# Counting one-hots with the edges innermost in pairs, in place of all sixteen

## The chip, the cores and the metric

The kernel runs on one core of a Trainium2 chip. The metric is the device time of one execution in microseconds, from the first instruction to the last and what lies around them; here the median of several runs. The engines named below are TensorE (PE in the rows, its weight loads PEld), VectorE (DVE), ScalarE (ACT), GpSimd (POOL) and SyncE (SP), which issues most of the DMAs.

## What is computed

A two-layer graph network over 12500 nodes and 200000 edges, 256 features a node. The first layer is an attention over the edges, summed at each edge's source node; the second a diffusion of 4 values a node along the edges; after each comes a residual and a layer norm:

```python
def _L0_gnn_ref(x, edge_index, edge_attr, ...):
    s, t = (edge_index[0], edge_index[1])
    ...
    compat = jnp.einsum('ehd,ehd->eh', qe, ke)
    attn = _segment_softmax(compat, s, n)
    msg = (v[t] * attn[..., None]).reshape(e, DIM)
    out = jax.ops.segment_sum(msg, s, num_segments=n)
...
edge_index = jnp.stack([src, dst])
x = _layernorm(x + _L0_gnn_ref(x, edge_index, edge_attr_18, ...))
x = _layernorm(x + _L1_gnn_ref(x, edge_index, ...))
```

The edges come in no order of their source. The kernel therefore sorts them first by blocks of 128 source nodes, and for that it has to know how many edges each source node has. That count is what this case is about: for each edge with source s, one is added at row s mod 128 and column s div 128 of a table of 128 x 98 numbers.

## The kernel before

The stages follow one another, each in a block of its own whose engines all come to its end before the next begins: constants (line 90), counting the edges (line 132), placing the nodes (line 250), sorting the edge records and projecting the nodes (line 312), then attention, its end, diffusion and finish. A stage's buffers are given back at its end.

Counting works on the source numbers laid out as 128 partitions x 98 chunks x 16 edge columns (P = 128, NCH = NB = 98, CT = 16). Before the loop VectorE cuts each number into its low 7 bits and the rest, both as bf16: `at_bf` (line 212) and `of_bf` (line 213), each 128 x 1568. `row_rep` holds the numbers 0 to 127, each sixteen times in a row (line 197).

The loop takes a chunk of 16 edge columns at a time; two chunks are written out in the code (h = 0 and 1), and `rounds` runs the pair 49 times. For chunk g VectorE makes two one-hot tables by comparison. `hot_p` (line 223) has for each partition 128 rows x 16 edges: row r, edge j is 1 where edge j's low part is r. `hot_b` (line 225) has 98 rows x 16 edges in the same way for the high part. Both lie with the sixteen edges innermost. TensorE then takes edge column j of both, for j = 0 to 15, and adds their product over the 128 partitions into `count_ps`, 128 x 98 in PSUM (line 238); column j of such a table is read with a step of 16 elements.

There are two slots of each table. VectorE waits at chunk g until the matmuls of chunk g-2 are done (`need(dve, counted, g - 1)`, line 222), TensorE waits until both tables of chunk g are there (`hot_ready`, line 236). A closing matmul with zeros (line 241) ends the accumulation; ScalarE copies the counts to SBUF (line 246), and the placing stage starts.

Beside the loop SyncE works off its own list: the rows of the bias, and 30 stores of blank records to DRAM (line 187), which have to be done before the stage ends.

Of the kernel before, what the change touches and what calls it, by code (L numbers as in the profile page):

```python
# [13 lines left out]
BF16 = mybir.dt.bfloat16  # L14
# [4 lines left out]
P = 128  # L19
# [4 lines left out]
NB = -(-N // P)  # L24
# [6 lines left out]
CT = 16  # L31
# [22 lines left out]
def need(engine, sem, count):  # L54

    if not (isinstance(count, int) and count <= 0):
        engine.wait_ge(sem, count)

def rounds(engine, n, body):  # L60

    body(0)
    with engine.Fori(1, n) as i:
        body(i)
# [55 lines left out]
def spread(ap, n):  # L120

    p, a = ap.shape
    return ap.unsqueeze(2).to_broadcast([p, a, n])

def over(ap, n):

    p, a = ap.shape
    return ap.unsqueeze(1).to_broadcast([p, n, a])

def count_edges(nc, k, c, src, dst, Wqkv, bqkv, w, bias_rows, ones_bf, e, rec_dram, counts):

    bias = k.sb("bias", [1, DH * 2 + DIM])

    bias_left = k.sb("bias_left", [1, DH * 2 + DIM])
    bias_parts = k.sb("bias_parts", [1, 3, DH * 2 + DIM], BF16)
    blank = k.sb("blank", [P, BLANK, REC])
    scratch = k.sb("scratch", [P, NCH * CT], I32)
    scratch2 = k.sb("scratch2", [P, NCH * CT], I32)  # L140
    at_bf = k.sb("at_bf", [P, NCH * CT], BF16)
    of_bf = k.sb("of_bf", [P, NCH * CT], BF16)
    row_rep = k.sb("row_rep", [P, P, CT], BF16)
    hot_p = k.sb("hot_p", [P, 2, P, CT], BF16)
    hot_b = k.sb("hot_b", [P, 2, NB, CT], BF16)
    count_ps = k.ps("count_ps", [P, NB])
    padded = k.sem("padded")
    weights_in = k.sem("weights_in")
    bias_step = k.sem("bias_step")
    bias_placed = k.sem("bias_placed")  # L150
    edges_in = k.sem("edges_in")
    blanks_out = k.sem("blanks_out")
    index_step = k.sem("index_step")
    hot_ready = k.sem("hot_ready")
    counted = k.sem("counted")
    all_counted = k.sem("all_counted")
    BLANKS = ST // BLANK

    with nc.Block() as block:
        @block.gpsimd  # L160
        def _(pool):

            nc.gpsimd.memset(e["src"][:, NCH - 1, :], -1).then_inc(padded, 1)
            nc.gpsimd.memset(e["dst"][:, NCH - 1, :], 0).then_inc(padded, 1)
            nc.gpsimd.memset(blank[:, :, :], 0.0).then_inc(padded, 1)
            pool.wait_ge(padded, 3)
            nc.gpsimd.memset(blank[:, :, LOC:LOC + 1], float(2 * P - 1)).then_inc(padded, 1)
            nc.gpsimd.memset(blank[:, :, DST:DST + 1].bitcast(I32), NB * P - 1).then_inc(padded, 1)

        @block.sync  # L170
        def _(sp):
            edges = [(e["src"], src), (e["dst"], dst)]
            sp.dma_start(e["src"][:, 0:FULL, :], src[0:FULL * P * CT].rearrange("(c p j) -> p c j", p=P, j=CT)).then_inc(edges_in, 16)
            sp.wait_ge(padded, 5)
            for to, of in edges:
                sp.dma_start(to[0:LAST_P, NCH - 1, 0:LAST_T],
                             of[FULL * P * CT:E].rearrange("(p j) -> p j", j=LAST_T)).then_inc(edges_in, 16)
            sp.dma_start(w[:, :, :], Wqkv.rearrange("(a p) n -> p a n", p=P)).then_inc(weights_in, 16)
            sp.dma_start(bias[:, :], bqkv.rearrange("(a n) -> a n", a=1)).then_inc(weights_in, 16)
            sp.dma_start(e["dst"][:, 0:FULL, :], dst[0:FULL * P * CT].rearrange("(c p j) -> p c j", p=P, j=CT)).then_inc(edges_in, 16)  # L180

            sp.wait_ge(bias_step, 5)
            for n in range(3):
                sp.dma_start(bias_rows[n:n + 1, :], bias_parts[:, n]).then_inc(bias_placed, 16)

            for n in range(BLANKS):
                sp.dma_start(rec_dram[n * P * BLANK:(n + 1) * P * BLANK, :].rearrange("(p r) w -> p r w", p=P),
                             blank[:, :, :]).then_inc(blanks_out, 16)
            sp.wait_ge(blanks_out, 16 * BLANKS)
            sp.wait_ge(edges_in, 64)  # L190
            sp.wait_ge(weights_in, 32)
            sp.wait_ge(bias_placed, 48)

        @block.vector
        def _(dve):
            nc.vector.memset(ones_bf[:, :], 1.0).then_inc(bias_step, 1)
            nc.vector.tensor_copy(row_rep[:, :, :], spread(c["row_bf"][:, :], CT)).then_inc(index_step, 1)
            dve.wait_ge(weights_in, 32)
            nc.vector.tensor_copy(bias_parts[:, 0], bias[:, :]).then_inc(bias_step, 1)
            dve.wait_ge(bias_step, 2)  # L200
            nc.vector.tensor_tensor(bias_left[:, :], bias[:, :], bias_parts[:, 0], ALU.subtract).then_inc(bias_step, 1)
            dve.wait_ge(bias_step, 3)
            nc.vector.tensor_copy(bias_parts[:, 1], bias_left[:, :]).then_inc(bias_step, 1)
            dve.wait_ge(bias_step, 4)
            nc.vector.tensor_tensor(bias_parts[:, 2], bias_left[:, :], bias_parts[:, 1], ALU.subtract).then_inc(bias_step, 1)
            dve.wait_ge(edges_in, 64)
            flat = e["src"][:, :, :].rearrange("p c j -> p (c j)")
            nc.vector.tensor_copy(e["src_f"][:, :], flat).then_inc(index_step, 1)
            nc.vector.tensor_scalar(scratch[:, :], flat, P - 1, None, ALU.bitwise_and).then_inc(index_step, 1)
            nc.vector.tensor_scalar(scratch2[:, :], flat, 7, None, ALU.arith_shift_right).then_inc(index_step, 1)  # L210
            dve.wait_ge(index_step, 4)
            nc.vector.tensor_copy(at_bf[:, :], scratch[:, :]).then_inc(index_step, 1)
            nc.vector.tensor_copy(of_bf[:, :], scratch2[:, :]).then_inc(index_step, 1)
            nc.vector.tensor_copy(e["at"][:, :], scratch[:, :])
            nc.vector.tensor_copy(e["of"][:, :], scratch2[:, :])
            dve.wait_ge(index_step, 6)

            def body(i):
                for h in range(2):
                    g = 2 * i + h  # L220

                    need(dve, counted, g - 1)
                    nc.vector.tensor_tensor(hot_p[:, h], row_rep[:, :, :],
                                            over(at_bf[:, bass.ds(g * CT, CT)], P), ALU.is_equal).then_inc(hot_ready, 1)
                    nc.vector.tensor_tensor(hot_b[:, h], row_rep[:, 0:NB, :],
                                            over(of_bf[:, bass.ds(g * CT, CT)], NB), ALU.is_equal).then_inc(hot_ready, 1)
            rounds(dve, NCH // 2, body)

        @block.tensor
        def _(pe):  # L230
            nc.tensor.matmul(count_ps[:, :], c["zeros_bf"][:, :], c["zeros_bf"][:, 0:NB], start=True, stop=False)

            def body(i):
                for h in range(2):
                    g = 2 * i + h
                    pe.wait_ge(hot_ready, 2 * g + 2)
                    for j in range(CT):
                        last = nc.tensor.matmul(count_ps[:, :], hot_p[:, h, :, j], hot_b[:, h, :, j], start=False, stop=False)
                    last.then_inc(counted, 1)
            rounds(pe, NCH // 2, body)  # L240
            nc.tensor.matmul(count_ps[:, :], c["zeros_bf"][:, :], c["zeros_bf"][:, 0:NB], start=False, stop=True).then_inc(all_counted, 1)

        @block.scalar
        def _(act):
            act.wait_ge(all_counted, 1)
            nc.scalar.activation(counts[:, :], count_ps[:, :], ACT.Copy).then_inc(all_counted, 1)
            act.wait_ge(all_counted, 2)
# [1526 lines left out]
```

## Time and profile before

| what | us |
|---|---|
| median of 3 runs | 7914.18 |
| lowest and highest run | 7902.74, 7915.47 |
| the profiled execution | 7906.29 |
| its span, first to last instruction | 7904.6 |
| counting loop, first comparison to closing matmul | 27.96 to 318.93 |

The profile is of one execution. Times in it count from the start of the span; what lies around the span is 1.7 us. Durations of TensorE's matmuls are modelled at their end, so the distance from one start to the next says more of its pace than a duration does. The granted clock is a share of 2.4 GHz; it has two levels, 1.2 and 2.4 GHz, and a stretch shows their mean.

### The profile page before, as it was taken

To read this page: it belongs to the slowest core of one execution; us is meant where nothing else is said; L and a number is where in the kernel's file an instruction comes from. 1 tells how busy PE (TensorE), PEld (TensorE's weight loads), DVE (VectorE), ACT (ScalarE), POOL (GpSimd) and SP (SyncE) were. 2 spreads that over 40 slices of the span, in tenths; PEclk is the share of its full clock that TensorE was granted. 3 is DMA by queue.
4 is the path that set the end of the run, shared out by engine and by line. 5 is a ranking of instruction groups with operands and counts; after the bars stand their busy time and mean duration, and the time that the engine had idled before them with its cause. 6 is when DMAs were issued, how large, how long until landed. Compare 5 with 4: busy or idle time off the path is not lost. (4 is left out here: it accounts for less than half of the span.)

```text
span 7904.6 us, 190542 instructions
## 1 busy us (share of the span) xinstructions
PE 6554.7 (83%) x42474; PEld 4849.9 (61%) x42475; DVE 5696.0 (72%) x21099; ACT 4209.5 (53%) x12397; POOL 4949.0 (63%) x4940
## 2 busy tenths in 40 slices
PE   8877777777776999999999999975688888888884
PEld 6655555556555777777777777765344444444443
DVE  6777777777776888888888888876455555555557
ACT  0133333333334666666666666632677777777773
POOL 0177777777774666666666666630677777777771
PEclk9987877787877999999999999985788888888887
DMA  4011111111114556555556655561200100011012
GB/s 146 12 39 37 39 37 39 37 39 37 39 36 128 164 166 168 163 167 163 163 164 168 168 163 167 164 121 47 15 14 14 14 14 14 14 14 14 14 14 67
DMA packets 653240, 633.14 MB, mean 80 GB/s; under 512 B 186600, under 2 KB 568143, under 8 KB 653008
## 3 DMA queue, kind: packets, MB, share of 16 engines
q0 software_dynamic: 211328, 358.86, 19.0%
q1 hardware_dynamic: 413456, 246.43, 11.3%
q10 hardware_dynamic: 28224, 25.70, 1.0%
q14 instruction: 201, 1.65, 0.1%
q8 instruction: 31, 0.51, 0.0%
HBM read 540.28 MB, written 90.16 MB: 80 GB/s over the span
## 5 line engine op out<-in xcount | busy, mean ns | idle before, releaser
L799 POOL DMA_INDIRECT attend_kv<-kv_dram,attend_rec x1680 | 1736.1, 1033 | 1152.3 <-PE attend_sum_ps L1082 642.7
L1448 POOL DMA_INDIRECT diffuse_far<-stalks_dram,diffuse_rec x1680 | 1668.3, 993 | 804.7 <-issue 510.1
L591 POOL DMA_INDIRECT records_dram<-sort_rec,sort_row x1564 | 1540.1, 985 | 524.2 <-issue 468.9
L1561 PE MATMUL diffuse_flow_ps<-diffuse_placed,diffuse_dst_hot 128*128 128x392 f32 x3360 | 1650.6, 607 | 223.0 <-DVE diffuse_placed L1524 222.2
L1082 PE MATMUL attend_sum_ps<-attend_kv,attend_hot 128*128 128x272 f32 x3360 | 1129.6, 422 | 109.0 <-DVE attend_kv L932 93.8
L576 ACT ACTIVATE sort_table<-sort_table_ps 128x98 f32<-128x98 f32 x1568 | 399.6, 255 | 1309.7 <-PE sort_table_ps L535 1225.7
L1524 DVE SCALAR_TENSOR_TENSOR diffuse_placed<-all_row,diffuse_of,diffuse_differs 128x392 f32<-128x392 f32 x1680 | 1006.0, 619 | 0.1
L499 PE MATMUL sort_other_ps<-all_ident,sort_src_f 128*128 128x128 f32 x1568 | 578.8, 369 | 463.9 <-DVE sort_junk_r L458 453.0
L953 DVE TENSOR_TENSOR all_sums<-all_sums,attend_sum_ps 128x272 f32 x1680 | 722.8, 430 | 248.5 <-PE attend_sum_ps L1082 240.0
L538 PE MATMUL sort_first_ps<-sort_table,sort_hot_pT 128*128 128x98 f32 x3136 | 861.5, 365 | 0.0
L1561 PEld LDWEIGHTS diffuse_flow_ps<-diffuse_placed,diffuse_dst_hot 128*128 128x128 f32 x3360 | 573.0, 214 | 246.3 <-DVE diffuse_placed L1524 221.7
L538 PEld LDWEIGHTS sort_first_ps<-sort_table,sort_hot_pT 128*128 128x128 f32 x3136 | 627.7, 248 | 109.5 <-issue 25.0
L499 PEld LDWEIGHTS sort_other_ps<-all_ident,sort_src_f 128*128 128x128 f32 x1568 | 263.0, 168 | 635.2 <-DVE sort_junk_r L458 600.7
L1082 PEld LDWEIGHTS attend_sum_ps<-attend_kv,attend_hot 128*128 128x128 f32 x3360 | 522.9, 196 | 166.7 <-issue 103.5
L820 ACT ACTIVATE attend_hot<-all_row,attend_rec 128x128 f32<-128x128 f32 x1680 | 534.0, 390 | 129.4 <-PE attend_sum_ps L1082 129.4
L1075 PE MATMUL attend_qk_ps<-attend_q,attend_hotT 128*128 128x128 f32 x3360 | 600.6, 275 | 0.0
L458 DVE SCALAR_TENSOR_TENSOR sort_junk_r<-sort_other_ps,sort_src_f,sorting_after 128x128 bf16<-128x128 f32 x1568 | 541.4, 345 | 65.2 <-PE sort_other_ps L499 46.8
L932 DVE TENSOR_TENSOR attend_kv<-attend_kv 128x512 f32<-128x512 f32 x840 | 569.5, 678 | 0.0
L1570 PEld LDWEIGHTS diffuse_near_ps<-diffuse_stalk_parts,diffuse_hotT 128*128 128x128 bf16 x1680 | 191.9, 114 | 599.2 <-issue 550.4
L1075 PEld LDWEIGHTS attend_qk_ps<-attend_q,attend_hotT 128*128 128x128 f32 x3360 | 517.4, 194 | 68.3 <-issue 1.2
L1505 DVE TENSOR_TENSOR diffuse_differs<-diffuse_far,diffuse_near 128x32 f32<-128x32 f32 x210 | 41.2, 196 | 714.5 <-DMA diffuse_far<-stalks_dram,diffuse_rec 714.5
L1074 PE MATMUL attend_qk_ps<-attend_rpe,attend_recT 114*128 114x256 bf16 x1680 | 465.6, 277 | 91.6 <-ACT attend_hotT L828 90.0
(238 smaller groups left out, 14555.6 us busy)
## 6 DMA issues: line engine op xcount, KB each, us to landing
attend_q<-queries_dram SPq DMA_DIRECT2D x1680, 64.0 KB
attend_kv<-kv_dram,attend_rec POOLq DMA_INDIRECT x1680
diffuse_far<-stalks_dram,diffuse_rec POOLq DMA_INDIRECT x1680
records_dram<-count_blank SPq DMA_DIRECT2D x30, 868.0 KB, 18.7
attend_rec<-records_dram SPq DMA_DIRECT2D x210, 124.0 KB
diffuse_rec<-records_dram SPq DMA_DIRECT2D x210, 124.0 KB
records_dram<-sort_rec,sort_row POOLq DMA_INDIRECT x1564
kv_dram<-sort_kv ACTq DMA_DIRECT2D x98, 192.0 KB
```

The costliest lines, as they stand in the source:

```text
L458: nc.vector.scalar_tensor_tensor(junk_r[:, j], other_ps[j % 2][:, :], src_f[:, h, j:j + 1], c["after"][:, :], ALU.is_equal, ALU.mult, accu ...
L499: nc.tensor.transpose(other_ps[j % 2][:, :], src_f[:, h, j:j + 1].to_broadcast([P, P]), c["ident"][:, :]).then_inc(turned, 1)
L538: nc.tensor.matmul(first_ps[j % 2][:, :], hot_pT[:, j % 2], table[:, j % 2], start=True, stop=True).then_inc(looked_up, 1)
L591: nc.gpsimd.indirect_dma_start(rec_dram[:, :], bass.IndirectOffsetOnAxis(ap=row[0:parts, h, j:j + 1], axis=0), rec[0:parts, h, j], None).t ...
L799: nc.gpsimd.indirect_dma_start(kv[:, turn.slot, t, 0:DH + DIM], None, kv_dram[:, :], bass.IndirectOffsetOnAxis(ap=rec[:, turn.slot, t, DST ...
L932: nc.vector.tensor_tensor(values, values, pair[:, :, DH + DIM:].unsqueeze(3).to_broadcast([P, 2, H, DV]), ALU.mult).then_inc(weighted, 1)
L953: nc.vector.tensor_tensor(into, into, sum_ps[t % 2][:, 0:SUM], ALU.add).then_inc(tile_added, 1)
L1075: last = nc.tensor.matmul(qk_ps[u % 2][:, w, 0:DH], hotT[:, turn.slot, t], q[:, t], start=False, stop=True)
L1082: nc.tensor.matmul(sum_ps[t % 2][:, 0:SUM], hot[:, s.slot, t], kv[:, s.slot, t, DH:], start=True, stop=True).then_inc(tile_summed, 1)
L1448: nc.gpsimd.indirect_dma_start(far[:, turn.slot, t], None, stalks_dram[:, :], bass.IndirectOffsetOnAxis(ap=rec[:, turn.slot, t, DST:DST + ...
L1524: nc.vector.scalar_tensor_tensor(placed[:, t], spread(c["row"][:, 0:NB], STALK), of[:, turn.slot, t:t + 1], over(differs[:, turn.slot, t], ...
L1561: nc.tensor.matmul(flow_ps[:, :, :], dst_hot[:, turn.slot, t], placed[:, t], start=False, stop=False).then_inc(tile_into, 1)
```

## The change

The one-hot tables get another layout. The sixteen edge columns of a chunk are split into 8 groups of 2 (`PAIR = 2`); a table is then 8 groups x 128 (or 98) rows x 2 edges. The two edges of a pair lie side by side, the rows follow at a step of 2 elements, and edge column j is read with that step at offset j // 2, j % 2. The comparisons write the same number of elements, 2048 and 1568, each as one run. `row_rep` holds each number twice instead of sixteen times (256 elements a partition, read again for each of the 8 groups), and the edge numbers of a pair are repeated over all rows of their group. No instruction is added, removed or moved on any engine; in the list of VectorE only the size of the copy that builds `row_rep` differs, 128 x 256 for 128 x 2048. Waits and semaphores are as before.

```diff
-    row_rep = k.sb("row_rep", [P, P, CT], BF16)
-    hot_p = k.sb("hot_p", [P, 2, P, CT], BF16)
-    hot_b = k.sb("hot_b", [P, 2, NB, CT], BF16)
+    PAIR = 2
+    row_rep = k.sb("row_rep", [P, P, PAIR], BF16)
+    hot_p = k.sb("hot_p", [P, 2, CT // PAIR, P, PAIR], BF16)
+    hot_b = k.sb("hot_b", [P, 2, CT // PAIR, NB, PAIR], BF16)
...
-            nc.vector.tensor_copy(row_rep[:, :, :], spread(c["row_bf"][:, :], CT)).then_inc(index_step, 1)
+            nc.vector.tensor_copy(row_rep[:, :, :], spread(c["row_bf"][:, :], PAIR)).then_inc(index_step, 1)
...
                     need(dve, counted, g - 1)
-                    nc.vector.tensor_tensor(hot_p[:, h], row_rep[:, :, :],
-                                            over(at_bf[:, bass.ds(g * CT, CT)], P), ALU.is_equal).then_inc(hot_ready, 1)
-                    nc.vector.tensor_tensor(hot_b[:, h], row_rep[:, 0:NB, :],
-                                            over(of_bf[:, bass.ds(g * CT, CT)], NB), ALU.is_equal).then_inc(hot_ready, 1)
+                    for hot, numbers, n in ((hot_p, at_bf, P), (hot_b, of_bf, NB)):
+                        rows = row_rep[:, 0:n, :].unsqueeze(1).to_broadcast([P, CT // PAIR, n, PAIR])
+                        mine = numbers[:, bass.ds(g * CT, CT)].rearrange("p (a b) -> p a b", b=PAIR).unsqueeze(2).to_broadcast([P, CT // PAIR, n, PAIR])
+                        nc.vector.tensor_tensor(hot[:, h], rows, mine, ALU.is_equal).then_inc(hot_ready, 1)
...
-                        last = nc.tensor.matmul(count_ps[:, :], hot_p[:, h, :, j], hot_b[:, h, :, j], start=False, stop=False)
+                        last = nc.tensor.matmul(count_ps[:, :], hot_p[:, h, j // PAIR, :, j % PAIR], hot_b[:, h, j // PAIR, :, j % PAIR], start=False, stop=False)
```

## Rows read from the trace of the kernel before

**Rows 1.** The page: busy us of each engine (share) and instructions.

```profile
PE 6554.7 (83%) x42474; PEld 4849.9 (61%) x42475; DVE 5696.0 (72%) x21099; ACT 4209.5 (53%) x12397; POOL 4949.0 (63%) x4940
```

**Rows 2.** Windows: busy us (instructions) of each engine, clock, DMA.

```profile
30.00:318.00 288.00, 287.88 (x1563) 229.18 (x1564) 204.69 (x195) 0.00 (x0) 0.00 (x0) 1.00 0.20 81
330.00:2360.00 2030.00, 1563.73 (x9009) 1193.12 (x9009) 1502.04 (x9955) 729.20 (x3427) 1521.47 (x1545) 0.79 0.15 38
```

**Rows 3.** Groups by line, 27 to 319 us: busy us, mean ns, idle before.

```profile
L238 PE MATMUL count_count_ps<-count_hot_b,count_hot_p 128*128 128x98 bf16 x1568 | 289.0, 365 | 27.0 <-DVE count_hot_b L225 27.0
...
L223 DVE TENSOR_TENSOR count_hot_p<-count_row_rep,count_at_bf 128x2048 bf16<-128x2048 bf16 x98 | 120.1, 1226 | 80.8 <-PE count_count_ps L238 80.8
L225 DVE TENSOR_TENSOR count_hot_b<-count_row_rep,count_of_bf 128x1568 bf16<-128x1568 bf16 x98 | 94.8, 968 | 0.0
```

**Rows 4.** Timeline, VectorE, steady loop: start, us, what [idle before].

```profile
151.29 1.23 DVE L223 TENSOR_TENSOR count_hot_p<-count_row_rep,count_at_bf 128x2048 bf16<-128x2048 bf16 x1 [0.82 <-PE count_count_ps L238]
...
154.25 1.23 DVE L223 TENSOR_TENSOR count_hot_p<-count_row_rep,count_at_bf 128x2048 bf16<-128x2048 bf16 x1 [0.85 <-PE count_count_ps L238]
```

**Rows 5.** Timeline of the loop's first two turns.

```profile
27.96 1.22 DVE L223 TENSOR_TENSOR count_hot_p<-count_row_rep,count_at_bf 128x2048 bf16<-128x2048 bf16 x1
29.10 0.97 DVE L225 TENSOR_TENSOR count_hot_b<-count_row_rep,count_of_bf 128x1568 bf16<-128x1568 bf16 x1
29.98 1.21 DVE L223 TENSOR_TENSOR count_hot_p<-count_row_rep,count_at_bf 128x2048 bf16<-128x2048 bf16 x1
...
30.12 2.24 PE L238 MATMUL count_count_ps<-count_hot_b,count_hot_p 128*128 128x98 bf16 x11 [27.02 <-DVE count_hot_b L225]
```

**Rows 6.** Timeline of the loop's end.

```profile
314.51 0.97 DVE L225 TENSOR_TENSOR count_hot_b<-count_row_rep,count_of_bf 128x1568 bf16<-128x1568 bf16 x1
...
318.93 0.26 PE L241 MATMUL count_count_ps<-sorting_zeros_bf 128*128 128x98 bf16 x1
...
319.95 0.50 PE L277 MATMUL place_within<-sorting_counts,sorting_before 128*128 128x98 f32 x1 [0.76 <-PEq L159]
```

**Rows 7.** Single lines of TensorE: ns min/median/max, first and last start.

```profile
L238 PEld LDWEIGHTS count_count_ps<-count_hot_b,count_hot_p x1568: 142/146/180, 30.1 to 318.6; 128*128 128x128 bf16 x196
L238 PE MATMUL count_count_ps<-count_hot_b,count_hot_p x1568: 357/366/397, 30.1 to 318.7; 128*128 128x98 bf16 x196
...
L1582 PEld LDWEIGHTS diffuse_hotT_ps<-diffuse_ident_bf,diffuse_hot x1680: 97/98/151, 5568.7 to 7736.5; 128*128 128x128 bf16 x187
...
L1099 PE MATMUL attend_recT_ps<-attend_ident_bf,attend_rec x1680: 219/219/325, 2433.5 to 5256.3; 128*114 128x128 bf16 x187
...
L1062 PE MATMUL attend_hotT_ps<-all_ident,attend_hot x1680: 272/273/474, 2438.6 to 5274.2; 128*128 128x128 f32 x187
```

**Rows 8.** Timeline, TensorE, bursts of later stages (adjacent columns).

```profile
4002.70 0.60 PE L1062 MATMUL attend_hotT_ps<-all_ident,attend_hot 128*128 128x128 f32 x4
...
4006.68 0.61 PE L1099 MATMUL attend_recT_ps<-attend_ident_bf,attend_rec 128*114 128x128 bf16 x8
...
6011.19 0.86 PE L1589 MATMUL diffuse_flow_ps<-diffuse_parts,diffuse_hot 128*128 128x4 bf16 x24
```

**Rows 9.** Groups by line: comparisons of sorting and placing.

```profile
L410 DVE TENSOR_TENSOR sort_hot_p<-sorting_row_bf,sort_at_bf 128x512 bf16<-128x512 bf16 x382 | 261.7, 685 | 0.0
L414 DVE TENSOR_TENSOR sort_hot_b<-sorting_row_bf,sort_of_bf 128x392 bf16<-128x392 bf16 x382 | 214.1, 561 | 0.0
...
L300 DVE TENSOR_TENSOR place_passed<-place_ends,place_number 128x1372 f32<-128x1372 f32 x1 | 1.6, 1587 | 0.0
```

**Rows 10.** Timeline, VectorE, before the loop.

```profile
3.00 2.53 DVE L197 COPY count_row_rep<-sorting_row_bf 128x2048 bf16<-128x2048 bf16 x1
14.57 0.42 DVE L199 CAST count_bias_parts<-count_bias 1x512 bf16<-1x512 f32 x1 [9.04 <-DMA count_bias<-in_L_gnn_bqkv_dram]
```

**Rows 11.** Line 187, stores of blank records: start range, time to landing.

```profile
L187 SPq DMA_DIRECT2D records_dram<-count_blank x30: 422/1258/3362, 21.2 to 64.7; - x30
...
DMA to landing us min/median/max: 3.8/18.7/24.5
```

## The prediction

> **What bounds the kernel now.** I read the page first: TensorE is its busiest engine, 83% of the span [rows 1], but that is a mean over eight stages, and the code that the change touches ends before 320 us. Busy time of TensorE is also a poor witness, since ends of matmuls are modelled. The next view is therefore that stretch by windows: from 30 to 318 us TensorE is busy 287.88 of 288.00 us with VectorE at 204.69, ScalarE and GpSimd at nothing, and the clock at 1.00, the upper of its two levels, 2.4 GHz [rows 2]. That stretch is the counting loop. Its groups [rows 3] say who waits: the matmuls of line 238 idle once, for the first one-hot (27.0 us), while VectorE's line 223 idles 80.8 us for the matmuls, 96 times, once in each turn but the first two. So TensorE sets the pace, 289.0 us for 1568 matmuls, 184 ns from one to the next.
>
> One turn is a chunk of 16 edge columns: two one-hot comparisons on VectorE, 16 matmuls on TensorE, two buffers. In the steady loop line 223 starts at 151.29 and 154.25, 2.95 us apart as over the whole loop (289.0/98), each time after an idle of 0.8 us that ends on a matmul [rows 4]. In the first two turns, where no buffer is awaited, the same pair starts at 27.96 and again at 29.98, 2.02 us apart [rows 5]. Those are the two rates in play: 2.95 us for 16 matmuls, 2.02 us for two comparisons. Nothing else is in the way at either end: the loop's end releases ScalarE's one copy and the short placing stage, whose first row stands 1 us behind it [rows 6], and the whole rest of the kernel queues behind that, so a microsecond saved in this loop is one off the span.
>
> **Why a matmul takes 184 ns here.** In line 238 both operands are read with 16 bf16 (32 bytes) from one column to the next. Its matmul lasts 366 ns at the median and its weight load 146 [rows 7]; a weight load of the same size with adjacent columns (line 1582) lasts 98 ns, and an adjacent bf16 matmul of 128 columns (line 1099) 0.22 us. Streams of adjacent columns show what the pace can be: eight bf16 matmuls over 128 columns with their weight loads pass in 0.61 us, so (0.61-0.22)/7 = 56 ns each; 24 with 4 columns pass in 0.86 us, at most 36 ns each, and these accumulate into one PSUM tensor as line 238 does, so neither the accumulation nor the weight loads cost 184 ns [rows 8]. What is left is the step between columns, about 1.9 ns for each of 98.
>
> **The matmuls after the change.** Columns will be 2 bf16 (4 bytes) apart. No row shows a bf16 operand with that step, so it is bounded: from below by adjacent bf16, 56 ns x 98/128 = 43 ns; from above by fp32 operands, whose adjacent columns are 4 bytes apart too, four over 128 columns in 0.60 us, (0.60-0.27)/3 = 110 ns, x 98/128 = 84 ns [rows 8]. The far bound is today's 184. I take 60, between the two near rows and nearer to bf16. Sixteen of them take 1.0 us (0.7 to 1.35). This is under 2.02 us, so VectorE becomes the bound of the loop; TensorE's pace then counts only in the last chunk. It would matter again from 2.02/16 = 126 ns.
>
> **The comparisons after the change.** They are as many (98 and 98) and as large. What changes is the order in which they walk: the output and the row numbers stay whole runs, the edge numbers are read as two adjacent values that repeat 128 (or 98) times, before the next two, where now sixteen adjacent values repeat. Today the two sizes cost 1226 and 968 ns [rows 3], (1226-968)/480 = 0.54 ns an element and 0.12 us fixed: two elements in each 1.07 ns. The sorting stage's comparisons of the same types, where one edge number repeats along the innermost run, cost 685 ns for 512 and 561 for 392 elements [rows 9]: 1.03 ns an element and 0.16 us fixed, one element at a time. The same rows of sorting speak on another doubt, whether reading one word again and again stalls: it does not there, nor for fp32 in line 300, 1587 ns for 1372 elements.
>
> The Trainium skill ("Vector Engine (DVE) Microarchitecture Reference", section 5.1) has the two-at-a-time mode taken when all operands are 2-byte, step by one along the innermost dimension and have more than one element there; two would do. Its section 5.2 speaks against the change: a port keeps the full rate only while it reads runs of at least two adjacent 4-byte words, and the edge numbers will come as one word, repeated. By that table (1.73 against 1.054 ns) the surcharge would be some 0.68 ns on each of 1808 double elements, an estimate of 1.2 us a chunk and of a kernel some 30 us slower than now (rival 2 below). No row here has the pattern.
>
> The loop then goes at 2.02 us a chunk. Its waits for a free buffer fall away: a chunk's matmuls start 0.05 us behind its second comparison [rows 5] and are through 1.0 us later plus 0.3 us for the last to end, while the buffer is asked for one whole chunk (2.02 us) later. The register instructions of the loop on VectorE's queue run beside the comparison in hand; where the wait is already met, line 225 follows 223 with none of them visible.
>
> **The sum.** First comparison at 27.96 as now, since it waits for the edges. 97 x 2.02 + 1.14 + 0.97 = 198.1, so the last comparison ends at 226.0, now at 315.48 (314.51 + 0.97) [rows 6]. From there to the closing matmul of line 241 it takes 3.45 us now (318.93); 16 x (184-60) ns = 2.0 us of that go, leaving 1.45. So line 241 starts at 227.5, 91.4 us earlier. The copy that builds the row numbers shrinks from 2048 to 256 elements, 2.53 us to some 0.4, worth nothing: behind it VectorE idles 9.04 us for the bias [rows 10]. What is late next at the loop's end: the stores of blank records, the last issued at 64.7 and landing within 24.5 us [rows 11], so by 90 us; the new end leaves them 137 us. The DMAs of those first 90 us do not stretch the comparisons: line 223 takes 1.22 us at 27.96 as at 151.29 (1.23).
>
> All later stages run the same instructions. The profiled execution took 7906.3 us (span 7904.6), the three timed runs 7902.7, 7914.2 and 7915.5. From the middle of these four, 7910, the sum gives 7819; I write 7820. From the lowest run it would be 7811, from the highest 7824.
>
> **TensorE's clock** is the main blur inside this forecast. Now TensorE has no gap in the loop; afterwards it works 1.0 of each 2.02 us. In sorting, where it also waits, the granted clock has a mean of 0.79 [rows 2], a mixture of 1.2 and 2.4 GHz. At the lower level my bounds double to 86 and 168 ns, 1.4 or 2.7 us a chunk: harmless at the lower end, 0.7 us over VectorE's pace at the upper. With the clock low for half of the loop and the upper bound, 49 x 0.7 = 34 us come back (7854). That sets the upper end of the range.
>
> **Rivals.**
> 1. *One element at a time.* VectorE treats the split pattern as it treats the sorting stage's. The comparisons cost 2048 x 1.03 + 160 = 2.27 and 1568 x 1.03 + 160 = 1.78 us, less the 0.17 us by which two follow closer than they last: 3.88 us a chunk, 98 of them 380 us, so line 241 at 27.96 + 380 + 1.45 = 409.6, 91 us later than now: about 8000. For it: the sorting rows, where the change from a run to a repeat halves the rate. Against: there the run of adjacent numbers is one long, here two. Chance 0.08.
> 2. *The repeated word stalls in part*, the mode being kept. The change is worth nothing from (2.95-2.02)/1808 = 0.51 ns more on each double element (2048 and 1568 elements a chunk make 1808), half of its 1.07 ns, and loses beyond. At just that half: 7910, with 7820 and 8000 as its ends. Against it stand the repeats in [rows 9] at full rate. Chance 0.08.
> 3. *TensorE does not profit*: it is slowed by any step beyond adjacency, as much at 4 bytes as at 32. The matmuls stay at 184 ns, VectorE idles as now: 7910, no change. Between 126 and 184 ns the gain is a part, 98 x 16 x (184 - pace). Against it: fp32 columns 4 bytes apart at 110 ns for 128. For it: no bf16 row of that step. Chance 0.07.
>
> **How the numbers follow.** Forecast 0.77, rivals 0.23. Differences under 0.2%, 16 us, are about what a measurement of this kernel can't tell from none. Faster: the forecast 0.77, half of rival 3 (0.03) and a quarter of rival 2 (0.02), 0.82. Slower: rival 1 and three eighths of rival 2, 0.11. Same: the rest, 0.07. The forecast's own range is 7803 to 7854: 91 us below the lowest run and 8 us of spread under it, and the clock's case above. The range holds it nearly whole; its top goes to 7856 to take in a little of rival 3.
>
> **What would show it.** In the changed profile: lines of the two comparisons still at about 1226 and 968 ns (rivals 1 and 2: up to 2.27 and 1.78 us); 2.02 us from one to the next; the idle of VectorE for matmuls gone and TensorE waiting for the second comparison in each of 98 chunks, some 1 us each; matmuls of 43 to 84 ns in a burst, lasting about 210 to 250 ns; weight loads near 98 ns; a granted clock that may fall under 1.00 between 30 and 228 us; line 241 near 227.5. A comparison over 1.3 us or a burst over 126 ns a matmul would make the prediction wrong.

## The result, and the profile after

| what | before, us | changed, us |
|---|---|---|
| median of 4 runs | 7914.83 | 7816.48 |
| lowest and highest | 7902.74, 7915.86 | 7810.60, 7823.56 |
| profiled execution, its span | 7906.29, 7904.6 | 7810.60, 7808.9 |
| first comparison to closing matmul | 27.96 to 318.93 | 28.04 to 227.36 |

The changed kernel is 1.2% faster: ratio 0.988, 95% interval 0.9862 to 0.9897. The loop takes 199.3 us for 291.0, 91.7 us less; the two spans differ by 95.7.

By windows (columns as in [rows 2]), the loop and two stretches of it:

```profile
30.00:225.00 195.00, 135.50 (x1552) 115.77 (x1552) 195.00 (x194) 0.00 (x0) 0.00 (x0) 0.64 0.29 120
30.00:60.00 30.00, 21.23 (x240) 18.12 (x240) 30.00 (x31) 0.00 (x0) 0.00 (x0) 0.99 1.02 417
...
100.00:140.00 40.00, 28.21 (x318) 24.05 (x317) 40.00 (x40) 0.00 (x0) 0.00 (x0) 0.54 0.00 0
```

It is the reverse of [rows 2]: VectorE is now busy all of the 195 us, TensorE 135.50. The clock's column falls to a mean of 0.64, from 0.99 in the first 30 us to 0.54 between 100 and 140 us. The groups of the loop (columns as in [rows 3]):

```profile
L239 PE MATMUL count_count_ps<-count_hot_b,count_hot_p 128*128 128x98 bf16 x1568 | 137.0, 268 | 87.5 <-DVE count_hot_b L227 87.5
L227 DVE TENSOR_TENSOR count_hot_p<-count_row_rep,count_at_bf 128x2048 bf16<-128x2048 bf16 x98 | 119.6, 1221 | 0.0
L239 PEld LDWEIGHTS count_count_ps<-count_hot_b,count_hot_p 128*128 128x128 bf16 x1568 | 116.9, 132 | 107.5 <-DVE count_hot_b L227 107.5
L227 DVE TENSOR_TENSOR count_hot_b<-count_row_rep,count_of_bf 128x1568 bf16<-128x1568 bf16 x98 | 95.2, 971 | 0.0
```

The two comparisons cost 1221 and 971 ns where they cost 1226 and 968, and VectorE's idle of 80.8 us is gone. In its place TensorE idles 87.5 us for the second comparison (27 of them before the first chunk). Single lines of TensorE in the loop (ns min/median/max, first and last start):

```profile
L239 PEld LDWEIGHTS count_count_ps<-count_hot_b,count_hot_p x1568: 95/142/147, 30.2 to 227.2; 128*128 128x128 bf16 x196
L239 PE MATMUL count_count_ps<-count_hot_b,count_hot_p x1568: 204/280/283, 30.2 to 227.3; 128*128 128x98 bf16 x196
```

The timeline of a chunk in the middle, and of the end:

```profile
100.79 1.22 DVE L227 TENSOR_TENSOR count_hot_p<-count_row_rep,count_at_bf 128x2048 bf16<-128x2048 bf16 x1
...
100.93 1.49 PE L239 MATMUL count_count_ps<-count_hot_b,count_hot_p 128*128 128x98 bf16 x16 [0.53 <-DVE count_hot_b L227]
101.93 0.97 DVE L227 TENSOR_TENSOR count_hot_b<-count_row_rep,count_of_bf 128x1568 bf16<-128x1568 bf16 x1
102.81 1.22 DVE L227 TENSOR_TENSOR count_hot_p<-count_row_rep,count_at_bf 128x2048 bf16<-128x2048 bf16 x1
...
102.95 1.49 PE L239 MATMUL count_count_ps<-count_hot_b,count_hot_p 128*128 128x98 bf16 x16 [0.53 <-DVE count_hot_b L227]
...
224.20 0.92 PE L239 MATMUL count_count_ps<-count_hot_b,count_hot_p 128*128 128x98 bf16 x16 [1.10 <-DVE count_hot_b L227]
225.20 0.97 DVE L227 TENSOR_TENSOR count_hot_b<-count_row_rep,count_of_bf 128x1568 bf16<-128x1568 bf16 x1
...
227.36 0.28 PE L242 MATMUL count_count_ps<-sorting_zeros_bf 128*128 128x98 bf16 x1
...
228.40 0.72 PE L278 MATMUL place_within<-sorting_counts,sorting_before 128*128 128x98 f32 x2 [0.76 <-PEq L160]
```

From one `hot_p` comparison to the next it is 2.02 us. A chunk's matmuls start with the end of its second comparison, and 16 of them pass in 1.49 us: (1.49 - 0.28)/15 = 81 ns each, a matmul lasting 0.28 us here. Near the end they pass in 0.92 us, (0.92 - 0.20)/15 = 48 ns each. Of the 98 bursts 80 pass at the slow pace, 15 at the fast one (0.91 to 0.98 us), and three change between the two. The next stage starts 1 us behind the closing matmul, as before.

Ahead of the loop, the shrunk copy, the wait behind it, and the first comparison, which starts where it did:

```profile
3.01 1.60 DVE L198 COPY count_row_rep<-sorting_row_bf 128x256 bf16<-128x256 bf16 x1
...
14.62 0.41 DVE L200 CAST count_bias_parts<-count_bias 1x512 bf16<-1x512 f32 x1 [10.01 <-DMA count_bias<-in_L_gnn_bqkv_dram]
...
28.04 1.22 DVE L227 TENSOR_TENSOR count_hot_p<-count_row_rep,count_at_bf 128x2048 bf16<-128x2048 bf16 x1
```

### The profile page after: what moved, and what is told of

It is laid out like the page before. It is cut to its first block and busy times, and to the rows that moved or that the text cites. A ratio compares the mean times of both kernels' runs of the same rounds, so it can differ in the third digit from the quotient of the medians.

```text
span 7808.9 us, 190542 instructions
## 1 busy us (share of the span) xinstructions
PE 6421.6 (82%) x42474; PEld 4750.7 (61%) x42475; DVE 5692.1 (73%) x21099; ACT 4208.5 (54%) x12397; POOL 4945.2 (63%) x4940
## 3 DMA queue, kind: packets, MB, share of 16 engines
q14 instruction: 201, 1.65, 0.1%
```

## Experiments

Of every kernel but the last two there is one run, with one run of the kernel before beside it. For these the time of the loop is read from the profile, since the whole run varies by more than what is asked (the last experiment shows where). "Pace" is the time from one counting matmul to the next, and a "burst" is the matmuls of one chunk. Each edit is to the changed kernel unless it says otherwise.

**Which operand's step cost the time.** One table at a time is put back to sixteen edges innermost. The table put back gets a table of row numbers of its own, copied ahead of the loop. First the moving one, whose columns stream through (`hot_b`; `hot_p` is loaded as weights):

```diff
-    hot_b = k.sb("hot_b", [P, 2, CT // PAIR, NB, PAIR], BF16)
+    PP, PB = 2, 16
+    hot_b = k.sb("hot_b", [P, 2, CT // PB, NB, PB], BF16)
```

> The changed kernel with one table put back: hot_b (the moving operand of the counting matmuls, 98 columns) lies with sixteen edges innermost again, step 32 bytes; hot_p (the weights) keeps its pairs. Theory M (the step of the moving columns sets the pace): 184 ns from matmul to matmul, loop of 98 chunks about 290 us, whole run as before, near 7910. Theory W (the step of the weight columns sets it): 45 to 82 ns as in the changed kernel, loop 199 us, near 7816. Both operands in turn, without overlap: something between, for example 120 to 150 ns, loop 200 to 235 us.

```profile
L241 PE MATMUL count_count_ps<-count_hot_b,count_hot_p 128*128 128x98 bf16 x1568 | 280.8, 359 | 27.3 <-DVE count_hot_b L229 27.3
L241 PEld LDWEIGHTS count_count_ps<-count_hot_b,count_hot_p 128*128 128x128 bf16 x1568 | 198.5, 127 | 109.3 <-DVE count_hot_b L229 27.4
L229 DVE TENSOR_TENSOR count_hot_p<-count_row_rep,count_at_bf 128x2048 bf16<-128x2048 bf16 x98 | 120.1, 1226 | 72.7 <-PE count_count_ps L241 72.7
```

The pace is 280.8/1568 = 179 ns, VectorE idles 72.7 us again, the run takes 7910.63 us (7916.35 for the kernel before beside it). Then the weights, with `PP, PB = 16, 2`:

> The mirror of the first: hot_p (weights, 128 columns) at a step of 32 bytes, hot_b in pairs. Theory M: the weight loads last some 145 ns as before but hide; pace under 126 ns, loop near 199 us, run near 7816. Theory W: 184 ns, 290 us, near 7910.

```profile
54.44 1.21 PE L241 MATMUL count_count_ps<-count_hot_b,count_hot_p 128*128 128x98 bf16 x16 [0.49 <-DVE count_hot_b L229]
...
102.94 1.53 PE L241 MATMUL count_count_ps<-count_hot_b,count_hot_p 128*128 128x98 bf16 x16 [0.49 <-DVE count_hot_b L229]
```

```profile
L241 PEld LDWEIGHTS count_count_ps<-count_hot_b,count_hot_p x1568: 141/159/189, 30.2 to 227.4; 128*128 128x128 bf16 x196
L241 PE MATMUL count_count_ps<-count_hot_b,count_hot_p x1568: 222/280/313, 30.2 to 227.5; 128*128 128x98 bf16 x196
```

(The second fence gives ns min/median/max and the first and last start.) Sixteen pass in 1.53 us, 83 ns each, in most chunks; the last starts at 227.5; the run takes 7814.40 us. So the step of the 98 moving columns set the pace, and theory W falls. The weights' step is not free, though it stays hidden here. It lengthens their load to 159 ns at the median, from 142, and adds some 2 ns to the slow pace; in five fast bursts, as the one at 54.44, the pace is 63 ns by the single starts, where the changed kernel's is 48. Beside slow moving columns it is the difference of the first run to the kernel before, 179 to 184.

**Where the cost begins.** With `PAIR = 8` columns are 16 bytes apart, with `PAIR = 4` 8 bytes.

```diff
-    PAIR = 2
+    PAIR = 8
```

> PAIR = 8: a step of 16 bytes between columns in both operands. VectorE's comparisons 1.22 and 0.97 us again. If the cost of a step begins only beyond 16 bytes: pace 45 ns (82 at the low clock), loop 199 us, near 7816. If every step that leaves a 16-byte line costs (each column in a line of its own): as at 32 bytes, 184 ns, loop 290 us, near 7910.

```profile
L239 PE MATMUL count_count_ps<-count_hot_b,count_hot_p 128*128 128x98 bf16 x1568 | 284.0, 362 | 27.3 <-DVE count_hot_b L227 27.3
...
L227 DVE TENSOR_TENSOR count_hot_p<-count_row_rep,count_at_bf 128x2048 bf16<-128x2048 bf16 x98 | 120.1, 1225 | 75.9 <-PE count_count_ps L239 75.9
```

The pace is 284.0/1568 = 181 ns, almost the whole cost of 32 bytes, and VectorE idles 75.9 us. Of the two readings offered, the second holds. The run took 7884.98 us, 31 less than the kernel before beside it, though its loop ends at 314 us; the rest of the difference lies behind the loop, and one run can't be read closer.

> PAIR = 4: a step of 8 bytes between columns, two columns in each 16 bytes. The run with a step of 16 bytes gave 181 ns from matmul to matmul, nearly the 184 of 32 bytes. If what costs is that each column is fetched from 16 bytes of its own (the first column of a pair pays, the second not), 8 bytes is cheap: under 100 ns, loop 199 us. If the cost grows with the step: about half of the way, 110 to 130 ns, loop 199 to 206 us with VectorE waiting a little. If only 4 bytes are free: about 180 ns, loop 286 us.

```profile
103.15 1.63 PE L239 MATMUL count_count_ps<-count_hot_b,count_hot_p 128*128 128x98 bf16 x16 [0.39 <-DVE count_hot_b L227]
```

(1.63 - 0.27)/15 = 91 ns: under 100 and far from 181. The matmuls hide behind VectorE, the last starts at 227.8 (227.3 in the changed kernel), and the run took 7832.25 us against 7933.99 beside it. The comparisons are 1230 and 981 ns there. So for this kernel 8 bytes would do as well as 4, and 16 cost as much as 32.

That 8 bytes cost nothing is not shown by it. 91 ns is 10 above the changed kernel's slow pace, but nearly twice its fast one. All 98 bursts of this run pass in 1.62 to 1.65 us, none in the 0.92 us that the changed kernel has in between, and the clock's column makes no difference to them (60 to 80 us at 1.00, 100 to 120 us at 0.50, the same busy time):

```profile
60.00:80.00 20.00, 16.13 (x161) 13.86 (x160) 20.00 (x21) 0.00 (x0) 0.00 (x0) 1.00 1.02 418
100.00:120.00 20.00, 16.12 (x161) 13.86 (x159) 20.00 (x21) 0.00 (x0) 0.00 (x0) 0.50 0.00 0
```

And 91 is half of 181. An estimate from these rows: if each stretch of 16 bytes that the moving columns enter takes 181/98 = 1.85 ns, then 98 columns take 181 ns with one column in it, 91 with two and 45 with four. The last is what 4 bytes measured in the fast bursts, 48 (46 in a run below); the slow pace of 81 would be another limit, behind which 45 hides. This fits every pace here, but a run at 8 bytes with TensorE at its fast pace, which would decide it, was not made.

The Trainium skill ("SBUF — State Buffer", Door 1: The DMA port swizzle, the note on cachelines) says that SBUF has lines of 16 bytes, that two accesses to a line are needed for full speed, and that one can step over 8 bf16 for free. The two runs agree with the line, as two columns in each 16 bytes take half of what one takes. That two are enough holds against the slow pace only (91 for 81 ns); against the fast one it is open. With the free step of 8 bf16, which is 16 bytes, they disagree for a moving operand: it measured 181 ns. The measurement decides.

**The first rival's price.** `PAIR = 1`: adjacent columns, each edge number alone on VectorE.

> PAIR = 1: the columns adjacent, each edge number repeated along the innermost run. The first rival's price: comparisons of 2.27 and 1.78 us, 3.88 us a chunk, loop 380 us, run about 8000. The rival that the pair did not matter: 1.22 and 0.97 us, near 7816.

```profile
L227 DVE TENSOR_TENSOR count_hot_p<-count_row_rep,count_at_bf 128x2048 bf16<-128x2048 bf16 x98 | 223.5, 2281 | 0.0
L227 DVE TENSOR_TENSOR count_hot_b<-count_row_rep,count_of_bf 128x1568 bf16<-128x1568 bf16 x98 | 174.6, 1781 | 0.0
```

```profile
102.35 1.49 PE L239 MATMUL count_count_ps<-count_hot_b,count_hot_p 128*128 128x98 bf16 x16 [2.42 <-DVE count_hot_b L227]
```

2281 and 1781 ns, the price worked out ahead to 11 ns; the closing matmul stands at 412.1, the run took 7995.56 us. So the pair does matter: with one number at a time the change lost 79 us to the kernel before beside it, with two it keeps the whole rate. The burst shows the other half: with adjacent columns sixteen matmuls pass in 1.49 us, as at 4 bytes. At this pace the step of 4 bytes costs TensorE nothing; all 98 bursts here are slow ones, so beside the fast pace the run shows nothing.

**Who bounds the loop, before and after.** A third comparison a chunk goes to a table that nobody reads:

```diff
+    again_done = k.sem("again_done")
+    again = k.sb("again", [P, 2, CT // PAIR, NB, PAIR], BF16)
...
+                    need(dve, again_done, g - 1)
+                    nc.vector.tensor_tensor(again[:, h], rows, mine, ALU.is_equal).then_inc(again_done, 1)
```

In the kernel before (there `again` has that kernel's layout):

> The kernel before with one more comparison a chunk on VectorE (98 rows, into a table nobody reads; the counts are whole). Theory (TensorE bounds the loop there): the 0.88 us go into VectorE's idle of 0.83 us, so 2.02 + 0.88 = 2.90 us of work against 2.95: loop within 5 us of 291 us, run near 7914. Rival (VectorE's own work was part of the pace): up to 98 x 0.88 = 86 us slower, 8000.

The closing matmul (count, ns, first and last start):

```profile
L246 PE MATMUL count_count_ps<-sorting_zeros_bf x1: 263/263/263, 319.9 to 319.9; 128*128 128x98 bf16 x1
```

It starts at 319.9, 1 us later than without the extra 95 us of comparisons (98 x 969 ns); the run took 7921.06 us, against 7933.99 for the kernel before beside it. In the changed kernel:

> The same additional comparison in the changed kernel. Theory (VectorE bounds the loop now, nothing else near it): 2.02 + 0.88 = 2.90 us a chunk, loop 285 us, 86 us more than the changed kernel: about 7902. Rival (TensorE's low clock, or waits for buffers, hold part of the pace): less than 80 us more.

```profile
L246 PE MATMUL count_count_ps<-sorting_zeros_bf x1: 280/280/280, 313.7 to 313.7; 128*128 128x98 bf16 x1
```

```profile
30.00:200.00 170.00, 87.28 (x940) 74.85 (x941) 170.00 (x177) 0.00 (x0) 0.00 (x0) 1.00 0.34 138
```

```profile
100.27 1.49 PE L243 MATMUL count_count_ps<-count_hot_b,count_hot_p 128*128 128x98 bf16 x16 [1.42 <-DVE count_hot_b L229]
```

It starts at 313.7, 86.3 us later than at 227.4, as expected to the microsecond. The run took 7915.97 us, 14 more than expected; the excess lies behind the loop. The same instruction is free in one kernel and costs its full 0.88 us in the other. The bound did move from TensorE to VectorE, and neither TensorE nor a buffer holds part of the pace.

**TensorE's clock.** Every counting matmul is doubled:

```diff
                     for j in range(CT):
+                        nc.tensor.matmul(again_ps[:, :], hot_p[:, h, j // PAIR, :, j % PAIR], hot_b[:, h, j // PAIR, :, j % PAIR], start=True, stop=True)
```

> The changed kernel with each counting matmul preceded by a second one with the same operands into a PSUM tensor that nobody reads, 32 matmuls a chunk (the counts are whole). It asks what TensorE's clock does to this loop. If the clock stays as low as in the changed kernel (mean 0.64, 82 ns a matmul for most chunks): 32 x 82 ns = 2.6 us a chunk, loop some 257 us, 58 us more, about 7874. If the denser TensorE is granted the full clock: 32 x 45 to 50 ns = 1.4 to 1.6 us, VectorE still bounds, loop 200 us, near 7816. A mixture lies between.

Its window, the first and the last of the 32 matmuls of one chunk, and the closing one:

```profile
30.00:200.00 170.00, 139.24 (x2669) 127.00 (x2670) 169.01 (x168) 0.00 (x0) 0.00 (x0) 1.00 0.34 138
```

```profile
100.40 0.22 PE L240 MATMUL count_again_ps<-count_hot_b,count_hot_p 128*128 128x98 bf16 x1 [0.37 <-DVE count_hot_b L228]
...
101.84 0.21 PE L241 MATMUL count_count_ps<-count_hot_b,count_hot_p 128*128 128x98 bf16 x1
```

```profile
229.20 0.20 PE L244 MATMUL count_count_ps<-sorting_zeros_bf 128*128 128x98 bf16 x1
```

The 32 start within 1.44 us, 31 steps of 46 ns; VectorE idles 1.0 us in the whole loop; it ends at 229.20, and the run took 7826.46 us. Twice the matmuls cost 2 us of loop. So the slow pace of the changed kernel, 81 ns, costs it nothing, and it is not a property of the layout: the same operands pass at 46 ns when TensorE has more to do. The clock's column does not tell the two apart everywhere. In the run before this one it stands at 1.00 (the second fence there), yet its bursts take 1.49 us (the third), and in the changed kernel it stands at 0.99 in the first 30 us, with bursts of 1.49 us. Why the column and the pace differ there stays open.

**A version that beats both.** VectorE bounds, ScalarE idles: it makes the last of the eight pairs of both tables, by |row - number| and then relu(1 - x).

```diff
+            act.wait_ge(index_step, 8)
+
+            def body(i):
+                for h in range(2):
+                    g = 2 * i + h
+                    need(act, counted, g - 1)
+                    for hot, number, n in ((hot_p, "at", P), (hot_b, "of", NB)):
+                        for z in range(PAIR):
+                            nc.scalar.activation(hot[:, h, VP, :, z], c["row"][:, 0:n], ACT.Abs, bias=e[number][:, bass.ds(g * CT + VP * PAIR + z, 1)], scale=-1.0).then_inc(far, 1)
+                    for m, hot in enumerate((hot_p, hot_b)):
+                        act.wait_ge(far, 4 * g + 2 * m + 2)
+                        nc.scalar.activation(hot[:, h, VP], hot[:, h, VP], ACT.Relu, bias=1.0, scale=-1.0).then_inc(act_ready, 1)
...
                     for j in range(CT):
+                        if j == VP * PAIR:
+                            pe.wait_ge(act_ready, 2 * g + 2)
```

VectorE's two comparisons cover pairs 0 to 6 (VP = 7). The changed kernel ran beside it as its control.

> A version meant to beat both: VectorE bounds the loop and ScalarE is idle in it, so ScalarE makes the last of the eight pairs of both tables (four activations of |row - number|, two of relu(1 - x)), VectorE seven of eight. VectorE's chunk: 7/8 of 3616 elements at 0.52 ns + 0.14 = 1.79 us. ScalarE: 4 x 0.31 + 2 x 0.31 = 1.8 us by the activations of the diffusion stage. Theory: loop of 98 x 1.8 = 176 to 180 us against 199, 20 us less than the changed kernel, about 7796. Rivals: ScalarE is slower than that for strided writes and becomes the bound (2.2 us a chunk or more: 7835), or the counting matmuls start later in a chunk and TensorE at its low clock (16 x 82 ns = 1.3 us) holds the buffers (1.9 to 2.0 us a chunk: 7810).

> The changed kernel again, beside the version with ScalarE, as its control: loop 199.3 us as before, median near 7816, within 10 us.

Groups of the loop, then its timeline and end:

```profile
L230 DVE TENSOR_TENSOR count_hot_p<-count_row_rep,count_at_bf 128x1792 bf16<-128x1792 bf16 x98 | 106.4, 1085 | 0.0
...
L230 DVE TENSOR_TENSOR count_hot_b<-count_row_rep,count_of_bf 128x1372 bf16<-128x1372 bf16 x98 | 84.9, 866 | 0.0
L259 ACT ACTIVATE count_hot_p<-all_row,sorting_at 128x128 bf16<-128x128 f32 x196 | 71.6, 431 | 27.0 <-DVE sorting_of L219 24.4 <-PE count_count_ps L244 1.9
L259 ACT ACTIVATE count_hot_b<-all_row,sorting_of 128x98 bf16<-128x98 f32 x196 | 64.6, 392 | 0.0
L262 ACT ACTIVATE count_hot_p<-count_hot_p 128x256 bf16<-128x256 bf16 x98 | 39.2, 400 | 0.0
L262 ACT ACTIVATE count_hot_b<-count_hot_b 128x196 bf16<-128x196 bf16 x98 | 34.3, 350 | 0.0
```

```profile
99.89 1.08 DVE L230 TENSOR_TENSOR count_hot_p<-count_row_rep,count_at_bf 128x1792 bf16<-128x1792 bf16 x1
...
101.68 1.09 DVE L230 TENSOR_TENSOR count_hot_p<-count_row_rep,count_at_bf 128x1792 bf16<-128x1792 bf16 x1
101.69 0.74 ACT L259 ACTIVATE count_hot_p<-all_row,sorting_at 128x128 bf16<-128x128 f32 x2
...
103.46 0.73 ACT L259 ACTIVATE count_hot_p<-all_row,sorting_at 128x128 bf16<-128x128 f32 x2
...
204.47 0.20 PE L247 MATMUL count_count_ps<-sorting_zeros_bf 128*128 128x98 bf16 x1
```

VectorE takes 1085 and 866 ns for seven eighths, and a chunk is 1.79 us; ScalarE's six activations start anew after 1.81 and 1.77 us, so both are full. From that we take it that the split can't be moved much; no other was tried. The loop ends at 204.47, in the control at 227.6. Medians: 7809.09 us (4 runs) against 7842.88 for the control (5 runs) and 7922.16 for the kernel before (9 runs); ratios to before 0.986 (0.9844 to 0.9876) and 0.9894 (0.9877 to 0.991). It beats both: the new version's slowest run, 7819.69, lies under the control's fastest, 7822.56. Of the 34 us between the two medians the loop explains 23; the expected 7796 was missed by 13, though the loop came out as forecast.

The control missed its expectation: 7842.88 us is 26 above the first median, though its loop is as long to 0.2 us. Where the rest lies, the first start and last start of a line of the attention stage and of one of the stage behind it show, first in the changed kernel's first profile, then in the control's:

```profile
L1063 PE MATMUL attend_hotT_ps<-all_ident,attend_hot x1680: 272/273/473, 2346.8 to 5183.5; 128*128 128x128 f32 x187
...
L1361 PE MATMUL settle_normalT_ps<-all_ident,settle_normal x196: 272/421/455, 5326.3 to 5431.7; 128*128 128x128 f32 x196
```

```profile
L1063 PE MATMUL attend_hotT_ps<-all_ident,attend_hot x1680: 272/273/476, 2351.2 to 5203.7; 128*128 128x128 f32 x187
...
L1361 PE MATMUL settle_normalT_ps<-all_ident,settle_normal x196: 272/421/454, 5348.3 to 5450.6; 128*128 128x128 f32 x196
```

From the first start of the one to the first of the other it is 2979.5 us in the first and 2997.1 in the second, with the same code. So 18 of the 32 us between the spans lie in the attention stage, 4 ahead of it and 10 behind it. In the twelve profiles of this case that stretch takes 2969.6 to 2997.1 us without any order by the change, so this is its own spread from run to run; its cause stays open.

## Why the prediction was right, and where not

The predicted 7820 us lies 4 from the measured 7816.48, inside 7803 to 7856, and the forecast case is the one that came. That it came within 4 us is in part luck: the same kernel's second median is 7842.88, 23 above the forecast though inside the range. By its steps:

- *TensorE bounds the loop, by the step between columns.* Shown: the idle of VectorE comes back when the moving table alone is put back (179 ns), and an extra comparison is free before and costs 86 us after. The prediction spoke of the step without saying in which operand; it is the moving one.
- *The comparisons keep their rate.* 1221 and 971 ns for 1226 and 968. Rival 1 did not come, but its price was right (2.28 and 1.78 us for 2.27 and 1.78).
- *Rival 2, a stall on the repeated word.* It did not come. The rule of the Trainium skill behind it ("Vector Engine (DVE) Microarchitecture Reference", section 5.2) would have made the comparisons 1.2 us a chunk longer, by the prediction's estimate; the runs show no surcharge for one word repeated. With section 5.1, by which two adjacent elements are enough for the double rate, they agree.
- *Rival 3, no profit on TensorE.* It fell: the pace went from 184 to 81 ns and less, and at the slow pace 4 bytes cost nothing beside adjacent columns. But its thought had a place: at 16 bytes all of the cost is there.
- *The pace of 60 ns a matmul.* This term was mis-sized. It is 81 ns in 80 of the 98 bursts and 48 in 15, inside the bounds of 43 to 84; sixteen at 81 take 1.3 us and not 1.0. It touched only the last chunk. From the last comparison's end at 226.17 to the closing matmul it took 1.19 us, for 1.45 taken. The 3.45 us of before held half a microsecond in which TensorE was still at the chunk ahead (318.93 - 16 x 0.184 = 315.99, the last comparison ended at 315.48). That backlog went with the bound, which the sum overlooked, and the slower pace took part of it back: two errors of opposite sign, so that 227.36 lies at the forecast 227.5 is luck in this small term.
- *The clock.* The prediction took it low for half of the loop, which would be a mean of 0.75; the column's mean fell to 0.64. It was harmless, since the pace of 81 ns is no more than the lower of the two bounds for the low level, 86 and 168. The extra 34 us at the range's top did not come, and with the fast pace throughout, in the doubled matmuls, the loop ended no earlier: the slow pace never bound.
- *Smaller signs.* Three that were listed came only in the fast bursts. Over the loop the weight loads are at 142 ns for 98, a matmul lasts 280 for 210 to 250, and TensorE waits 0.53 us in most chunks for some 1 us.
- *The sum.* 91.4 us were forecast for the loop, 91.7 measured in the first profile. Up to the attention stage nothing is added: its first transposing matmul starts at 2438.6 before [rows 7] and at 2346.8 after, 91.8 us apart. The whole run gained 98.4 us by the first medians and 79.3 by the later ones; the difference to 91.7 is of the size of the spread of the attention stage and what follows, and is put down to it.
- *The copy.* "Some 0.4" us was wrong, it took 1.60; it stayed covered, with 10.01 us of idle behind it. The same copy took 0.46 us where it stood later (last section), so what was wrong is that nothing was counted for the place where it stands.

## What to carry to other kernels

Read a slow stream of short matmuls by its pace, not its busy time, and look at the byte step of the moving operand: here 16 or 32 bytes from column to column gave 179 to 184 ns for 98 columns, 8 bytes 91, and 4 bytes 81 or 46 to 48. A step that hides behind a slow pace, or behind another engine, need not be free once that is gone. A layout can give both engines what they want, if the innermost run is just as long as the elementwise engine needs to keep its double rate (two bf16 here) and no longer. Once the bound has moved, work that was free becomes dear, and the next gain is on the new bound's idle neighbours.

## What the runs showed of the hardware that was not expected

- The moving operand at a step of 16 bytes costs nearly what it costs at 32: 181 and 184 ns for 98 columns, 91 at 8 bytes, 81 at 4 and at 2 (slow bursts), 46 to 48 at 4 when the bursts are fast. But for the slow 81 this is near 1.85 ns for each 16 bytes entered, an estimate from the 181.
- The weights' step matters little but not nothing: at 32 bytes for 4 the fast pace was 63 ns for 48, the slow one 83 for 81.
- A kernel with twice the matmuls ran them at 46 ns each where the single ones took 81, so that 1568 added matmuls made the loop 2 us longer.
- The granted clock's column stood at 1.00 in runs whose bursts passed at 81 ns as well as in one at 46.
- The copy of 256 elements took 1.60 us, from 3.01 to 4.61, with GpSimd clearing the blank records beside it from 2.91 to 4.45. In the run with the moving table put back the same copy stands second, behind the copy of 2048 elements, and took 0.46 us. So its 256 elements alone are not what takes 1.60 us. The clearing, which ends 0.16 us before the first copy does, is the likely hold, but no run moves it away.

```profile
5.46 0.46 DVE L200 COPY count_row_rep<-sorting_row_bf 128x256 bf16<-128x256 bf16 x1
```
